# Scan stage of a state-space block: where the drives and the C products are made

## The edit

Of every four steps three drives are turned (before: two) and three C products are made on GpSimd (before: two). GpSimd's products get a third buffer, in the upper half of what held four rows of B (now two); there is a fifth state buffer. TensorE adds a step's product three steps later instead of one, and starts a chunk's sum, turns the gated sum and projects it at other steps. The product dt x u of a chunk is made and turned a chunk earlier. Since both drives of a slot can now be turned ones, ScalarE sets the first decay of each sequence in the slot to zero before it writes a decay there, and VectorE's clearing ahead of the stage is left out.

```diff
--- before.py
+++ after.py
@@ -38,19 +38,21 @@
 TILES = 4
 NOWHERE = TOPK * NT * P
 MS = NG * NS
-STATES = 4
-B_ROWS = 4
+STATES = 5
+B_ROWS = 2
 C_ROWS = 4
+POOL_RING = 3
+ADD_LAG = 3
 
 
 def turned_drive(m):
 
-    return m % 2 == 0
+    return m % 4 != 3
 
 
 def pool_weighs(m):
 
-    return m % 2 == 0
+    return m % 4 != 3
 
 
 TURNED_STEPS = [m for m in range(MS) if turned_drive(m)]
@@ -147,7 +149,8 @@
         dtlr, bc_f = x_dbl[0:DR, :], x_dbl[DR:DR + 2 * NS, :]
         dtu_turned = gate_w[:].rearrange("p e f -> p (e f)").rearrange("p (t d) -> p t d", t=NT)
         up_flat = up_w[:].rearrange("p e f -> p (e f)")
-        pool_read = [up_flat[:, i * NH * GW:(i + 1) * NH * GW] for i in range(2)]
+        pool_read = [up_flat[:, i * NH * GW:(i + 1) * NH * GW] for i in range(2)]\
+            + [normed[:].rearrange("p t d -> p (t d)")[:, B_ROWS * GW:]]
         scaled = [up_flat[:, (2 + i) * NH * GW:(3 + i) * NH * GW].rearrange("p (t d) -> p t d", t=GT) for i in range(2)]
         bc_turned = y_row[:].rearrange("p r d -> p (r d)").rearrange("p (t n) -> p t n", t=NT)
         skip_w = rows[:].rearrange("p r d -> p (r d)")[:, 0:NH * P].rearrange("p (h n) -> p h n", h=NH)
@@ -155,12 +158,13 @@
 
         def scan_buffer(t):
             return t[:].rearrange("p a b -> p (a b)").rearrange("p (s n) -> p s n", s=2)
-        b_row = normed[:].rearrange("p t d -> p (t d)").rearrange("p (s n) -> p s n", s=B_ROWS)
+        b_row = normed[:].rearrange("p t d -> p (t d)")[:, 0:B_ROWS * GW].rearrange("p (s n) -> p s n", s=B_ROWS)
 
         drive_lo = scan_buffer(x0)
         drive = [drive_lo[:, 0, :], drive_lo[:, 1, :]]
         state_lo = scan_buffer(hid)
-        state = [state_lo[:, 0, :], state_lo[:, 1, :], aT[:, NH * GW:], actT[:].rearrange("p a n -> p (a n)")]
+        state = [state_lo[:, 0, :], state_lo[:, 1, :], aT[:, NH * GW:], actT[:].rearrange("p a n -> p (a n)"),
+                 down_w[:].rearrange("p e i d -> p (e i d)")[:, NT * P + NH * GW:]]
         decay_sb = [t[:].rearrange("p a n -> p (a n)") for t in (sg, act)]
         read = tT[:].rearrange("p (s n) -> p s n", s=2)
 
@@ -442,21 +446,22 @@
                 k = POOL_READS.index(m)
                 pool.wait_ge(c_in[k % C_ROWS], 16 * (k // C_ROWS + 1))
                 pool.wait_ge(scan_done, m + 1)
-                if k >= 2:
-                    pool.wait_ge(y_added, POOL_READS[k - 2] + 1)
-                g.tensor_tensor(pool_read[k % 2].rearrange("p (h t) -> p h t", h=NH),
+                if k >= POOL_RING:
+                    pool.wait_ge(y_added, POOL_READS[k - POOL_RING] + 1)
+                g.tensor_tensor(pool_read[k % POOL_RING].rearrange("p (h t) -> p h t", h=NH),
                                 state[m % STATES].rearrange("p (h t) -> p h t", h=NH),
                                 c_row[:, k % C_ROWS, :].unsqueeze(1).to_broadcast([P, NH, GW]), ALU.mult)\
                     .then_inc(pool_read_done, 1)
 
+            dtu_of(1)
             pool.wait_ge(dt_ready, NG)
             for m in range(-3, MS):
                 if m >= 0 and pool_weighs(m):
                     weigh(m)
                 if 0 <= m + 3 < MS and not turned_drive(m + 3):
                     drive_of(m + 3)
-                if m >= 0 and m % NS == 2 and m // NS + 1 < NG:
-                    dtu_of(m // NS + 1)
+                if m >= 0 and m % NS == 6 and m // NS + 2 < NG:
+                    dtu_of(m // NS + 2)
             gather_and_scatter(1)
 
 
@@ -658,6 +663,9 @@
                     if m >= 2:
                         eng.wait_ge(scan_done, m - 1)
                     out_v = slot_bank[m % 2].rearrange("p h (b l) -> p h b l", l=L)
+                    if turned_drive(m - 2):
+                        s.activation(out_v[:, :, :, 0:1], ones[:, 0:NH * GB].rearrange("p (h b l) -> p h b l", h=NH, l=1),
+                                     ACT.Copy, scale=0.0)
                 c, n = m // NS, m % NS
                 s.activation(out_v[:, :, :, 1:L], dt[:, :, bass.ts(c, GB), 1:L], ACT.Exp, scale=a_col[:, n:n + 1])\
                     .then_inc(decay_ready, 1)
@@ -675,10 +683,12 @@
                 if turned_drive(m):
                     scale_rows(m)
                 decay_of(m)
-                if m >= NS and m % NS in (6, 7):
-                    yg_out(m // NS - 1, m % NS - 6)
-                if m // NS + 1 < NG and m % NS in (13, 15):
-                    dtu_out(m // NS + 1, (m % NS - 13) // 2, bank[:, 7, :])
+                if m >= NS and m % NS in (6, 8):
+                    yg_out(m // NS - 1, (m % NS - 6) // 2)
+                if m in (2, 4):
+                    dtu_out(1, (m - 2) // 2, bank[:, 7, :])
+                if m // NS + 2 < NG and m % NS in (13, 15):
+                    dtu_out(m // NS + 2, (m % NS - 13) // 2, bank[:, 7, :])
             for h in range(NH):
                 yg_out(NG - 1, h)
             ffn(1)
@@ -866,7 +876,8 @@
             def flip_later(q, half):
                 if half == 0:
                     pe.wait_ge(dtu_ready, q)
-                    pe.wait_ge(x_added, q - 1)
+                    if q > 2:
+                        pe.wait_ge(x_added, q - 2)
                 pe.wait_ge(dtu_taken, 2 * q + half)
                 flip_dtu(q, half, bank[:, 7, :])
 
@@ -902,7 +913,7 @@
                 if pool_weighs(m):
                     k = POOL_READS.index(m)
                     pe.wait_ge(pool_read_done, k + 1)
-                    src = pool_read[k % 2]
+                    src = pool_read[k % POOL_RING]
                 else:
                     k = DVE_READS.index(m)
                     pe.wait_ge(read_done, k + 1)
@@ -916,9 +927,9 @@
             def turn_gated(c, h):
                 if h == 0:
                     pe.wait_ge(gated_ready, c + 1)
+                    pe.wait_ge(dtu_taken, 2 * min(c + 3, NG))
                     if c >= 1:
                         pe.wait_ge(x_added, c)
-                        pe.wait_ge(dtu_taken, 2 * min(c + 1, NG))
                 pe.wait_ge(yg_ready, NH * c + h)
                 for i in range(GT):
                     ins = t.transpose(bank[:, 7, bass.ts(i, P)], gated[:, i, bass.ts(h, P)], ident[:])
@@ -943,22 +954,29 @@
             for m in range(2):
                 if turned_drive(m):
                     turn_drive(m)
+            start_y(0)
             for m in range(MS):
+                c, j = m // NS, m % NS
+                if c > 0 and j == 2:
+                    start_y(c)
                 if m + 2 < MS and turned_drive(m + 2):
                     turn_drive(m + 2)
-                if not pool_weighs(m):
-                    spread_c(m)
-                if m % NS == 1:
-                    start_y(m // NS)
-                if m > 0:
-                    add(m - 1)
-                if m >= NS and m % NS in (3, 4):
-                    turn_gated(m // NS - 1, m % NS - 3)
-                if m >= NS and m % NS == 7:
-                    out_project(m // NS - 1)
-                if m // NS + 1 < NG and m % NS in (11, 13):
-                    flip_later(m // NS + 1, (m % NS - 11) // 2)
-            add(MS - 1)
+                if m + 1 < MS and not pool_weighs(m + 1):
+                    spread_c(m + 1)
+                if m >= ADD_LAG and (m - ADD_LAG) % NS != NS - 1:
+                    add(m - ADD_LAG)
+                if c > 0 and j == 1:
+                    add(m - 2)
+                if c > 0 and j in (3, 5):
+                    turn_gated(c - 1, (j - 3) // 2)
+                if c > 0 and j == 8:
+                    out_project(c - 1)
+                if m in (0, 2):
+                    flip_later(1, m // 2)
+                if c + 2 < NG and j in (11, 13):
+                    flip_later(c + 2, (j - 11) // 2)
+            for m in range(MS - ADD_LAG, MS):
+                add(m)
             for h in range(NH):
                 turn_gated(NG - 1, h)
             out_project(NG - 1)
@@ -1208,9 +1226,8 @@
                             u[:, :, 0:GB, :], ALU.mult).then_inc(dtu_first, 1)
             softplus(1)
             for i in range(2):
-                v.memset(decay_sb[i].rearrange("p (h b l) -> p h b l", h=NH, l=L)[:, :, :, 0:1], 0.0)
-            dve.wait_ge(dtx_taken, NG)
-            v.memset(slot_bank[1].rearrange("p h (b l) -> p h b l", l=L)[:, :, :, 0:1], 0.0).then_inc(zero_ready, 1)
+                ins = v.memset(decay_sb[i].rearrange("p (h b l) -> p h b l", h=NH, l=L)[:, :, :, 0:1], 0.0)
+            ins.then_inc(zero_ready, 1)
             softplus(2)
             softplus(3)
 
@@ -1261,7 +1278,7 @@
                     weigh(m - 1)
                 if m >= NS and m % NS == 1:
                     gate(m // NS - 1)
-                if m >= NS and m % NS == 9:
+                if m >= NS and m % NS == 10:
                     add_x(m // NS - 1)
             if not pool_weighs(MS - 1):
                 weigh(MS - 1)
```

## The program it belongs to

```python
def step(h, inp):
    dt_t, b_t, c_t, u_t = inp
    a_bar = jnp.exp(dt_t[:, :, None] * a_diag)
    h = a_bar * h + (dt_t * u_t)[:, :, None] * b_t[:, None, :]
    y = jnp.einsum('bdn,bn->bd', h, c_t) + D * u_t
    return (h, y)
...
y = ys.transpose(1, 0, 2)
return jnp.einsum('bld,de->ble', y * jax.nn.silu(z), W_out)
```

## Baseline

| | before |
|---|---|
| median of 3 runs | 648.87 us |
| profiled execution: time, span | 646.67 us, 644.8 us |
| TensorE busy | 475.0 us (74%) |
| VectorE busy | 434.9 us (67%) |
| ScalarE busy | 346.5 us (54%) |
| GpSimd busy | 318.7 us (49%) |
| 305 to 325 us, within the scan stage: TensorE, VectorE, ScalarE, GpSimd busy in 20 us | 16.19, 20.00, 12.54, 18.00 us |
| TensorE's granted clock there | 1.00 |

### One profiled run, no edit

One profiled execution on the slowest core, in us unless ns is written; L12 is line 12 of the kernel. 1 busy time (PEld: TensorE's weight loads), 2 busy tenths in 40 slices (PEclk: granted clock), 3 DMA queues, 4 the chain that ended last, 5 costly groups with the idle time before them and its releaser, 6 DMA issues.

```text
span 644.8 us, 10660 instructions
## 1 busy us (share of the span) xinstructions
PE 475.0 (74%) x3350; PEld 412.0 (64%) x3350; DVE 434.9 (67%) x916; ACT 346.5 (54%) x588; POOL 318.7 (49%) x239
## 2 busy tenths in 40 slices
PE   3713999999817932987787897897670399999970
PEld 3612999999803422765565675775570299999970
DVE  6676344444369557899998999996768634444435
ACT  4602566666306797567666667762450266666620
POOL 1003677776400001987887887774000367677730
PEclk9755999999958975789998889888565599999995
DMA  8700111112040060332232232300740011111207
GB/s 308 250 5 13 42 49 48 44 50 45 11 131 0 14 129 22 77 95 91 82 98 83 80 96 87 94 22 0 290 167 1 17 43 50 38 49 51 43 12 195
DMA packets 33893, 48.66 MB, mean 75 GB/s; under 512 B 5612, under 2 KB 22321, under 8 KB 33072
## 3 DMA queue, kind: packets, MB, share of 16 engines
q1 hardware_dynamic: 28848, 38.66, 19.5%
q0 software_dynamic: 4992, 9.32, 5.6%
HBM read 40.36 MB, written 8.52 MB: 76 GB/s over the span
## 4 chain that ended last, share of the span: by engine, by line
PE 60%; DVE 25%; ACT 6%; issue 5%; DMA 3%; POOL 1%; DVEq 0%; SPq 0%; POOLq 0%; ACTq 0%
PE bank L753 22%; PE bank L764 11%; PE bank L912 7%; PE bank L880 5%; PE bank L887 4%; ACT up_w L647 3%; DVE hid L1231 3%; DVE x L1161 3%; DVE stats L982 2%; PE bank L898 2%; DVE normed L993 2%; PE bank L722 1%; PE bank L931 1%; DVE dtu L1099 1%; PE bank L743 1%
## 5 line engine op out<-in xcount | busy, mean ns | idle before, releaser
L397 POOL DMA_INDIRECT rows<-t_rows,source x78 | 82.0, 1052 | 157.6 <-DVE dest L1118 120.2
L1125 DVE TENSOR_TENSOR actT<-bank,sg 128x512 f32<-128x512 f32 x78 | 53.9, 692 | 122.7 <-PE bank L753 121.5
L437 POOL TENSOR_TENSOR x<-dtu,normed 128x1024 f32<-128x1024 f32 x32 | 75.8, 2367 | 75.4 <-DVEq L1202 75.4
L753 PE MATMUL bank<-tT,x 128*128 128x128 f32 x832 | 103.9, 280 | 0.0
L753 PEld LDWEIGHTS bank<-tT,x 128*128 128x128 f32 x832 | 100.0, 197 | 0.0
L405 POOL DMA_INDIRECT y_rows<-y_row,dest x78 | 78.1, 1001 | 41.2 <-DVE y_row L1140 21.4
L764 PE MATMUL bank<-down_w,actT 128*128 x624 | 82.6, 275 | 0.1
L526 ACT ACTIVATE sg<-bank 128x512 f32<-128x512 f32 x78 | 46.5, 597 | 63.1 <-PE bank L753 63.1
L764 PEld LDWEIGHTS bank<-down_w,actT 128*128 128x128 f32 x624 | 75.8, 192 | 0.4 <-issue 0.4
L534 ACT ACTIVATE x<-gate_w 128x512 f32 x52 | 32.8, 630 | 63.6 <-DVE dest L1118 44.3
L662 ACT ACTIVATE bank<-dt,a_col 128x1020 f32<-128x1020 f32 x32 | 35.6, 1113 | 52.9 <-DVE hid L1231 28.4
(11 more groups left out here) (168 smaller groups left out, 942.9 us busy)
## 6 DMA issues: line engine op xcount, KB each, us to landing
normed<-bc_rows SPq DMA_DIRECT2D x32, 256.0 KB, 3.2
c_row<-bc_rows SPq DMA_DIRECT2D x32, 256.0 KB, 3.2
gate_w<-in_gate_w SPq DMA_DIRECT2D x2, 2048.0 KB, 8.9
up_w<-in_up_w SPq DMA_DIRECT2D x2, 2048.0 KB, 13.3
down_w<-in_down_w SPq DMA_DIRECT2D x2, 2048.0 KB, 17.8
t_rows<-normed SPq DMA_DIRECT2D x2, 1024.0 KB, 5.3
normed<-y_rows SPq DMA_DIRECT2D x8, 256.0 KB, 4.4
x<-y_rows SPq DMA_DIRECT2D x8, 256.0 KB, 4.9
```

The costliest lines, as they stand in the source:

```text
L397: g.indirect_dma_start(out=rows[:, b, :], out_offset=None, in_=t_rows, in_offset=bass.IndirectOffsetOnAxis(ap=source[:, n:n + 1], axis=0), ...
L437: g.tensor_tensor(drive[k % 2].rearrange("p (h t) -> p h t", h=NH), dtu[:, :, bass.ts(c, GW)], b_row[:, k % B_ROWS, :].unsqueeze(1).to_bro ...
L753: ins = t.matmul(bank[:, 2 * k + m % 2, bass.ts(i, P)], w_now[n % W_RING][:, k, bass.ts(i, P)], tile[:, n % TILES, :], start=True, stop=True)
L1125: v.tensor_tensor(actT[:, m % 2, :], bank[:, 2 + m % 2, :], sg[:, m % 2, :], ALU.mult).then_inc(mul_done, 1)
```

## On the chip

Change in run time: +2.4%.

The changed kernel took 665.45 us in the median of four runs (664.25 to 666.06), beside 649.66 us for the kernel before in the same runs: a ratio of 1.0241, with a 95% interval of 1.0216 to 1.0267. It is slower, by 15.8 us. The profiled executions lie 19.5 us apart: 16.2 us of that in the scan stage, 1.1 ahead of its first scan and 2.2 behind its last.

The account below looks back on a forecast made before the run. VectorE was taken to bound the scan stage; a round's work falling from 10.94 to 9.83 us saves 17.8 us over sixteen rounds, 11 us remaining after waits. Forecast 638 us, 8 times in 10 between 630 and 647.

Parts of the forecast that it names:

- The bound: Scan stage: VectorE bounds it, its instructions following without a gap; four scans and two products take 10.94 us per four steps.
- the gross gain: Scan stage: one of two products per round leaves VectorE, saving 1.11 us a round, 17.8 us over sixteen rounds.
- The later sums and the third product buffer: Chunk borders: these should take the wait there away and return some time; no separate size given.
- four copies per chunk come on top: ScalarE, scan stage: four copies per chunk added to 9.55 us of decays and scalings per round and a small clearing.
- The net of 11 us: Scan stage: of the 17.8 us saved, 11 us expected to remain after VectorE's small waits in most rounds.
- The counter-case: Scan stage: ScalarE's and TensorE's chain sets the pace, 12.4 us a round, 7 us slower, about 656 us; slower 0.11.
- the border terms: Chunk borders, in the counter-case: a further 1 us a round on top of their present 1 us.
- The estimate of that chain: Scan's end to TensorE's turned drive: decay 1.12, scaling 1.69, turning 1.09; 3.9 us and clearing against two scans, 4.36 us.
- a reason for small waits: Scan stage: VectorE waits a little in most rounds, more where TensorE's clock is low; no separate size given.
- the prediction's sums: Work per round of four steps: VectorE 9.83 us, ScalarE 9.55 us, GpSimd 9.48 us, some extra work not included.

Follow-up runs that it names:

- both mends: Changed kernel with TensorE's sums moved ahead of the turned drives and ScalarE's copies of the turned dt x u moved to later steps: 645.23 us, ratio 0.9909.

## Review

### Why the prediction was wrong

Main cause: the change lets TensorE add each step's product three steps later and leaves that sum behind the next turned drive in TensorE's program, so that TensorE and ScalarE come to wait for each other, and VectorE for TensorE's drives. With the lag alone put back to one step the kernel took 647.9 us, 17.5 us less than the 665.45 us of the change and level with before (ratio 0.9996, 0.9963 to 1.0029). With the lag kept and the sums moved ahead of the turned drives it took 645.0 us, 20.5 us less. Both edits turn one knob: between the turned drives of steps m + 2 and m + 3 TensorE makes the sum of step m - 3 in the changed kernel, m - 2 with the sums moved ahead, and m - 1 at a lag of one, as before the change.

The loop has a second link, ScalarE's copies of the turned dt x u. Of the 16.2 us that the scan stage lost, 13.8 lie in the two chunks that hold such copies. With only these copies moved to later steps (and one transpose for them) the kernel took 650.7 us; with both mends it took 645.2 us, so the two gains do not add.

- The bound and the gross gain were right. VectorE bounded the stage, and one of two products per round of four steps was to save 17.8 us on it; its busy time in the scan stage fell by 16.5 us (181.24 to 164.73).
- The step that failed: "The later sums and the third product buffer should take the wait at the chunk border away, which returns some." The lag was counted as a gain and cost 17.5 us, as much as the whole saving. In the changed kernel TensorE's order is turned drive, spread of C, sum. The drive waits for ScalarE's scaling (30.5 us in 14 waits), and a product that has long been ready waits with it: one ready at 430.93 us was summed at 438.60, though TensorE had stood idle for 2.84 us until 436.06. The next drive, scaled by 439.12 us, then stood behind that sum until 440.36, and VectorE waited for it. GpSimd's three buffers came free late too (44.3 us of waits), though VectorE's scans waited only 4.2 us for GpSimd. At the border itself the wait was never one for sums: before, the gatings of the first three chunks had not waited, and the first scans of the last three chunks had waited 1.25, 1.61 and 0.88 us for a turned drive. In the changed kernel those gatings waited about 2 us each for sums.
- The copies of the turned dt x u were counted as work ("four copies per chunk come on top") and given no wait. Six of them waited 19.3 us for transposes further back in TensorE's order, and so held up the scaling that TensorE waited for: five of TensorE's waits were 2.27 or 2.28 us long, one copy and one scaling (0.60 + 1.69 us). Moved to later steps they brought the kernel to 650.7 us, all of the gain in the two chunks that hold them (56.7 to 46.0 us, 51.9 to 47.3 us).
- The net of 11 us was mis-sized for the same reason. VectorE's idle time was taken to grow by some 7 us; it grew by 32.7 us, from 7.65 to 40.39, of which 30.2 us in all are scans waiting for a turned drive. With the sums moved ahead it still grew by 10.8 us, to 18.4.
- The counter-case named ScalarE's and TensorE's chain for the third drive as the pace, with 12.4 us a round and 656 us. Its sum does not come out: 9.83, 1.5, 1 and 1 us make 13.3 a round, or 12.3 with one of the border terms; the round measured 12.8. The wait that it named is the one that VectorE shows, but the third turned drive alone does not make it that long: with all three drives turned and the sums moved ahead the kernel took 645.0 us. With both shares put back and the late sums, the larger rings and the earlier dt x u kept it took 669.6, there with VectorE waiting for the sums themselves (18.1 us). The estimate of that chain, 3.9 us and a clearing against 4.36 us of scans, fits the chunk where TensorE kept its clock: with the sums moved ahead the third chunk, at a granted clock of 0.97, took 43.55 us, 10.9 us a round.
- TensorE's clock was thought of only as a reason for small waits. Its granted mean was 0.74 in the first chunk of the changed kernel and 0.84 with the sums moved ahead. The same instructions of the scan stage kept TensorE busy 166.7 us in the one and 152.0 us in the other. Whether the lower clock mostly follows from the waits or lengthens them in its own right no run separates, since none changed it alone.

Left open: how much of the 17.5 us came back through GpSimd's buffers (its waits for sums fell from 44.3 us to none), and how much through TensorE's shorter waits and its clock. The new shares with none of the new pacing were not run. The best run with them took 645.0 us, a ratio of 0.9934 to before, about 4 us of the 17.8. In its profiled execution the scan stage is 6.7 us shorter than before (188.89 to 182.19) and the whole only 1.5 us; the rest is lost ahead of the first scan and behind the last, and was not taken apart.

### What to carry to other kernels

In an engine that works through its program in order, put work whose inputs are long ready ahead of work that waits for another engine; here that was worth 20.5 us. Whoever delays a consumer by some steps should ask which waits then stand in front of it, and what then stands behind it. When the busy times of several engines lie close together (9.48 to 9.83 us a round for three of them by the prediction's sums), they do not give the time; look for the loops of waits: who stands in whose queue behind what.

### What the runs showed of the hardware

TensorE's clock halved after a short wait. After an idle 2.84 us that followed dense work, the granted clock read 1.00 from 436 to 437 us and 0.50 (1.2 GHz) from 438.5 to 444 us, while the engine was busy all of that time, and 0.89 from 444 to 446 us. A sum of eight instructions took 1.91 us in it (at 442.07 us) and 1.04 us behind it (at 444.97). The Trainium skill, on the page "TensorE: Matmul & The Clock Gate", in Part 1 on the clock gate, says that the throttled clock is the default and that activity releases it; the fall after an idle spell and the rise after busy work agree.

A sum of TensorE did not overtake a turned drive that waited, though the inputs of the sum were ready 5.1 us before the drive began (430.93 against 436.06 us). The same page of the Trainium skill, under "Architectural detail", says that this engine's queue may pull weight loads ahead of matmuls; in the last chunk a drive's weight loads began at 440.15 us, beside the sum ahead of it that ran to 440.57, which agrees, and nothing in these rows shows a matmul pulled ahead.
